# Graph attention, two layers, one core: the last six row tiles turned by the matrix engine, the peak of pw taken there, a third quarter buffer and half rows of E in the second attention

## Chip, cores, metric

One core of a Trainium2 chip. The metric is device time in microseconds (us); before and after are both the median of several executions of the whole kernel. PE is the matrix engine (TensorE), PEld its weight load, DVE VectorE, ACT ScalarE, POOL GpSimd, SP the engine whose queue issues nearly all DMAs here.

## What is computed

Two graph layers over 4096 nodes with 512 features and one 4096x4096 adjacency matrix, each followed by a residual and a layer norm.

```python
def _L0_gnn_ref(inputs, adjacency, weight, weight_u, weight_v, bias, proj_w, proj_b):
    support = (inputs @ weight).reshape(N, H, D).transpose(1, 0, 2)      # H = 4, D = 128
    f1 = jnp.einsum('hnd,hdo->hn', support, weight_u)[:, None, :]
    f2 = jnp.einsum('hnd,hdo->hn', support, weight_v)[:, :, None]
    logits = f1 + f2
    w = jnp.where(logits >= 0, logits, SLOPE * logits)
    masked = w * adjacency[None]
    mask = masked != 0
    attn = jax.nn.softmax(jnp.where(mask, masked, NEG), axis=-1) * mask
    out = jnp.einsum('hij,hjd->hid', attn, support).transpose(1, 0, 2).reshape(N, H * D)
    return out + bias + inputs @ proj_w + proj_b

def _L1_gnn_ref(x, adj, weight, bias, node_w, edge_w):
    node_att = jax.nn.softmax(x @ node_w, axis=0)
    h = x @ edge_w
    e = jnp.where(adj > 0, h @ h.T, NEG_BIG)
    combined_att = node_att * jax.nn.softmax(e, axis=1)
    return adj * combined_att @ (x @ weight) + bias

x = _layernorm(x + _L0_gnn_ref(x, adj, ...), axis=-1)
x = _layernorm(x + _L1_gnn_ref(x, adj, ...), axis=-1)
```

## The kernel before

The kernel has four stages, one after the other: `front`, `attend0`, `project1` and `attend1`. All engines run programs written by hand, in order, with semaphores between them; nothing is scheduled by a compiler, so the order of work on each engine is that of the code. The change touches `front` and `attend1`.

**front.** The input x lies in 32 row tiles of 128 rows (`NT`). Every operand of a matmul is split into a high and a low half in f16, and a product is three passes of four matmuls (`PASSES`). For tile t ACT writes the high half (`high_x`, scaled), DVE the low half (`low_x`), both into a ring of four slots (`rows`, `NR` = 4). SP then turns the two halves by DMA transposes into `xT[t]` (`turn_rows`, L269). `high_x(t)` waits until tile t - 4 has been turned, since it reuses its slot. PE multiplies `xT[t]` with `pw`, the projection weight with the identity added for the residual (`project(t, 1)`, L388), DVE takes the result out as y (`finish_y`), and SP stores y to memory between the transposes. The weight pw needs a scale of its own: its absolute maximum is taken per partition by DVE (L588) and then over the partitions by POOL (L356, `partition_all_reduce`); `power_of_two` (L707 to L710) makes the scale from it, and only then are `pw_parts` written.

For the attention keys PE makes f1 and f2 of each tile, with a folded weight (`keys`, L400, 12 matmuls of 8 columns), and ACT takes them out (`finish_keys`, L475). Keys of tile t may start when those of tile t - 2 have been taken out. `KEYS` says when: the last entry holds keys 25 to 31, one after the other, behind the projection of tile 25. When all keys are there, f1, f2, their maxima and the exponentials follow, and PE projects the last six tiles (`LATE` = 6) and then runs 32 projections with w0 (`project(t, 0)`).

**attend1.** For each row tile t of E = h h^T (32 tiles, `NC` = 8 chunks of 512 columns) only the chunks on and right of the diagonal are computed (`logits`, L1568). Each computed piece is saved (`save`, L1630), turned on PE (L1582), taken out (`unload`) and stored to `e_scratch`; the left part of a later row is loaded from there (`load_e`, L1500) into `pr[t % 2]`. For each piece DVE adds the mask `neg` and keeps a maximum (`mask_piece`, L1693); `neg` is a ring of four chunks loaded by SP (L1471) and made by POOL (L1539). After the row maximum, ACT takes the exponentials of the row in two halves (`exps`, L1620), and then the row goes in four quarters of 1024 columns: ACT makes the high half (`high`, L1651), DVE the low half (`low`, L1715), SP turns both (`turn_p`, L1489), and PE multiplies with v two row tiles later (`values(t - 2, i)`, L1595, 12 matmuls for each of 8 groups). A quarter is held in one of two buffers, so `high(t, q)` waits until quarter q - 2 has been turned:

```python
                if q >= 2:
                    act.wait_ge(pT_in[q - 2], t * 32 + 32)
                elif t:
                    act.wait_ge(pT_in[q + 2], t * 32)
```

In the loop over i = 0 to 8 of row tile t, quarters of row t - 1 are made at i = 0, 1, 5 and 7 (`HIGH_AT`) and turned at i = 1, 3, 5 and 7; at i = 6 SP stores a finished row, waits until that store has landed, and loads the next row of x1 (`rows`, L1478, L1481). `load_e(t)` stands at the head of the loop and waits until all four low quarters of row t - 2 are made, since they are read from the same buffer.

## Time and profile before

| | |
|---|---|
| median of 3 runs | 2483.58 us (2483.07 to 2484.41) |
| the profiled execution | 2479.91 us, of which the span on the core is 2478.1 us |
| granted TensorE clock over the span | 0.991 |
| PE busy | 2390.8 us (96%) |
| PEld busy | 1640.9 us (66%) |
| DVE busy | 1669.0 us (67%) |
| ACT busy | 1486.2 us (60%) |
| DMA | 395.02 MB, mean 159 GB/s |

Busy times are sums over the span of all four stages, so they say who works, not who is waited for in a stage. The times below are counted from the start of the span.

### The profile page before, as it was taken

The page shows a single profiled execution, that of the slowest core. Times are in us where ns is not written, and L with a number is a line of the kernel's source. Part 1 is how long each engine was busy: PE and PEld are TensorE (multiplying, and loading weights), DVE is VectorE, ACT ScalarE, POOL GpSimd, SP SyncE. Part 2 cuts the span into 40 slices and gives each one's busy share as a digit, 9 for nine tenths or more (in the row PEclk, how much of TensorE's full clock was granted, in tenths as well). Part 3 has the DMA queues.
Part 4 walks back from the last instruction along what each step waited for, and adds up shares of the span by engine and source line. Part 5 has one row for each costly group of instructions (what it writes and reads, how often), then busy time and mean ns, then how long its engine had stood idle before and what let it go on. Part 6 is the DMA issues. An engine that isn't in the chain of part 4 may idle for free. (4 is left out here: it accounts for less than half of the span.)

```text
span 2478.1 us, 58233 instructions
## 1 busy us (share of the span) xinstructions
PE 2390.8 (96%) x23650; PEld 1640.9 (66%) x23650; DVE 1669.0 (67%) x4731; ACT 1486.2 (60%) x2385; POOL 249.6 (10%) x305
## 2 busy tenths in 40 slices
PE   6798999999999999999999999999999999999997
PEld 3444999999999999999744445555545444444443
DVE  6568999999999999999955233333343344455553
ACT  2368888888888888878533334344454444445442
POOL 0000000000000000000000011111112122222331
PEclk9999999999999999999999999999999999999999
DMA  8776484848484848463253265565666667788885
GB/s 225 175 248 152 126 193 134 196 136 198 136 198 135 199 134 193 134 125 113 50 135 85 68 148 135 137 145 142 157 162 159 170 174 190 193 213 213 209 203 139
DMA packets 753741, 395.02 MB, mean 159 GB/s; under 512 B 485688, under 2 KB 713536, under 8 KB 751424
## 3 DMA queue, kind: packets, MB, share of 16 engines
q1 hardware_dynamic: 749232, 382.91, 62.5%
q10 hardware_dynamic: 4240, 8.39, 1.0%
q8 instruction: 185, 3.03, 0.5%
q14 instruction: 84, 0.69, 0.1%
HBM read 182.46 MB, written 91.29 MB: 110 GB/s over the span
## 5 line engine op out<-in xcount | busy, mean ns | idle before, releaser
L998 PE MATMUL bank<-xs,mask 128*128 128x129 f16 x16384 | 969.1, 220 | 21.5 <-DVE mask L1107 18.8
L998 PEld LDWEIGHTS bank<-xs,mask 128*128 128x128 bf16 x16384 | 950.3, 97 | 40.6 <-DVE mask L1107 33.0
L1036 ACT ACTIVATE sign<-f2b,f 128x512 bf16<-128x512 f32 x1024 | 671.1, 714 | 154.8 <-DVE mask L1107 150.7
L1595 PE MATMUL bank<-v,pT 128*128 128x512 f16 x3072 | 692.0, 380 | 7.3 <-DMA pT<-low_row 7.0
L1107 DVE TENSOR_SCALAR mask<-sign,qm 128x512 bf16<-128x512 bf16 x2048 | 599.3, 346 | 11.3 <-PE bank L998 0.5
L1595 PEld LDWEIGHTS bank<-v,pT 128*128 128x128 f16 x3072 | 300.6, 98 | 342.9 <-DMA pT<-low_row 10.2
L1568 PE MATMUL bank<-hT 128*128 128x512 f16 (+3 forms) x1728 | 367.1, 362 | 2.3 <-PEq L1207 2.3
L1097 DVE TENSOR_TENSOR sign<-sign,aT 128x1024 bf16<-128x1024 bf16 x512 | 349.3, 682 | 6.2 <-ACT sign L1036 6.2
L1693 DVE CUSTOM_DVE_ANT_0 pr<-bank,neg 128x512 f32<-128x512 f32 (+3 forms) x144 | 93.0, 646 | 338.1 <-PE bank L1568 337.8
L1630 ACT ACTIVATE e_row<-bank 128x512 f32<-128x512 f32 (+2 forms) x136 | 75.9, 558 | 404.5 <-DVE cmax L1693 404.4
L1715 DVE TENSOR_TENSOR low_row<-pr,high_row 128x1024 f16<-128x1024 f32 x128 | 163.7, 1280 | 227.6 <-ACT high_row L1651 227.5
L1568 PEld LDWEIGHTS bank<-hT 128*128 128x128 f16 x1728 | 166.0, 98 | 181.5 <-issue 4.6
L1539 POOL TENSOR_SCALAR neg<-neg 128x512 bf16<-128x512 bf16 x252 | 198.6, 788 | 723.8 <-DMA neg<-adj_scratch 695.0
L1651 ACT ACTIVATE high_row<-pr 128x1024 f16<-128x1024 f32 x128 | 134.3, 1052 | 148.7 <-DMA pT<-low_row 148.5
L1620 ACT ACTIVATE pr<-pr,st,small 128x2048 f32<-128x2048 f32 x64 | 133.9, 2092 | 3.2 <-DVE st L1706 2.4
L1693 DVE CUSTOM_DVE_ANT_0 pr<-pr,neg 128x512 f32<-128x512 f32 (+3 forms) x136 | 87.9, 665 | 51.6 <-POOL neg L1539 30.0
L1027 ACT ACTIVATE row_bf<-stage 128x1024 bf16<-128x1024 f32 x112 | 116.9, 1044 | 0.0
L388 PE MATMUL bank<-pw_parts,xT 128*128 128x512 f16 x384 | 93.1, 395 | 21.0 <-ACT pw_parts L470 19.4
L1244 POOL TENSOR_SCALAR neg<-neg 128x512 bf16<-128x512 bf16 x4 | 2.9, 721 | 1047.7 <-issue 1047.4
L1640 ACT ACTIVATE e_col<-bank 128x512 f32<-128x512 f32 (+2 forms) x136 | 75.4, 555 | 28.2 <-PE bank L1582 26.6
L1582 PEld LDWEIGHTS bank<-ident,e_row 128*128 128x128 f32 x496 | 62.0, 141 | 38.5 <-ACT e_row L1630 13.0
L1582 PE MATMUL bank<-ident,e_row 128*128 128x128 f32 x496 | 76.9, 274 | 10.9 <-ACT e_col L1640 5.9
(152 smaller groups left out, 1375.4 us busy)
## 6 DMA issues: line engine op xcount, KB each, us to landing
stage<-in_adj_dram SPq DMA_DIRECT2D x128, 512.0 KB, 4.8
adj_scratch<-row_bf SPq DMA_DIRECT2D x128, 256.0 KB, 3.1
neg<-adj_scratch SPq DMA_DIRECT2D x256, 128.0 KB, 2.6
e_scratch<-e_col SPq DMA_DIRECT2D x112, 256.0 KB, 2.4
y_scratch<-x_in SPq DMA_DIRECT2D x32, 256.0 KB, 3.8
f2b<-f_scratch SPq DMA_DIRECT2D x32, 256.0 KB, 4.3
y<-y_scratch SPq DMA_DIRECT2D x8, 1024.0 KB, 5.7
x_scratch<-y SPq DMA_DIRECT2D x8, 1024.0 KB, 4.3
```

Of the source, the lines that this page charges most:

```text
L998: op = nc.tensor.matmul(slot(h % 2, i), mask[:, t4, br, it * P:(it + 1) * P], xs[:, h, bass.ds(q * 4 + t4, 1), br, pt, 0:XW].rearrange("p ...
L1036: last = nc.scalar.activation(sign[:, q % 2 * 2 + u, j, :], f2b[:, h % 2, :], ACT.Sign, bias=k.f12[:, h, bass.ds(q * 4 + 2 * u + j, 1)])
L1097: nc.vector.tensor_tensor(out=both, in0=both, in1=aT[:, bass.ds(q * 4 + 2 * u, 2), :].rearrange("p j n -> p (j n)"), op=ALU.mult).then_inc ...
L1107: last = nc.vector.tensor_scalar(mask[:, t4, br, :], sign[:, q % 2 * 2 + u, j, :], 0.0, k.qm[:, br, h, bass.ds(q * 4 + t4, 1)], op, ALU.mult)
L1539: nc.gpsimd.tensor_scalar(neg[:, j, :], neg[:, j, :], -1.0, BIG, ALU.add, ALU.mult).then_inc(neg_done[j], 1)
L1568: last = nc.tensor.matmul(logit_bank[g % NB][:, cols], hT[:, a, j, t * P:(t + 1) * P], hT[:, b, j, c * IC + cols.start:(c + 1) * IC], star ...
L1582: last = nc.tensor.transpose(bank[3][:, j * P:(j + 1) * P], e_row[:, n % 2, j * P:(j + 1) * P], ident[:])
L1595: last = nc.tensor.matmul(bank[6 + t % 2][:], pT[:, g // 2, a, g % 2 * 4 + j, :], v[:, b, g * 4 + j, :], start=(g == 0 and j == 0 and a == b),
L1620: nc.scalar.activation(e, e, ACT.Exp, bias=st[:, u, 1:2], scale=k.inv_e2, accum_out=st[:, u, col:col + 1]).then_inc(s["exp_done"], 1)
L1651: nc.scalar.activation(high_row[:, q % 2, :], pr[:, u, q * QC:(q + 1) * QC], ACT.Copy).then_inc(s["hi"], 1)
L1693: nc.vector.tensor_tensor_reduce(out=row, in0=e, in1=neg[:, i % 4, cols], scale=1.0, scalar=-3.3e38, op0=ALU.add, op1=ALU.max, accum_out=c ...
L1715: nc.vector.tensor_tensor(out=low_row[:, q % 2, :], in0=pr[:, u, q * QC:(q + 1) * QC], in1=high_row[:, q % 2, :], op=ALU.subtract).then_in ...
```

## The change

In `front`: SP turns only tiles 0 to 25, and starts the high half of a tile as soon as ACT has written it. Tiles 26 to 31 are turned on PE (`turn_tile`, eight transposes of 128x128 in f16 against `ident_f16`, into two banks), between the keys, and ACT and DVE copy one bank each into `xT` (`copy_turned`). The peak of pw over partitions goes through PE: a transpose of the column of 128 maxima into one row, a maximum by DVE on one partition, and a matmul with a row of ones that spreads it again. POOL no longer has that step. In `attend1`: a third pair of quarter buffers (`third_row`), so a quarter waits for quarter q - 3; `exps(t - 1, 0)` stands behind `save` for row tiles 1 and 2; from row tile 18 on, columns 0 to 2047 of a row of E are loaded by a DMA of their own in the loop of the row tile before (`load_first`); storing a finished row (i = 4) and loading the next row of x1 (i = 8) are apart.

```diff
--- before.py
+++ after.py
...
+    def turned(t, a):
+        return bank[(4, 5, 6, 7, 0, 1)[(2 * (t - NT + LATE) + a) % 6]][:].bitcast(F16)
     def half(t, mm_, part):
...
-                sp.wait_ge(x_low, t + 1)
                 for a in range(2):
+                    sp.wait_ge((x_high, x_low)[a], t + 1)
                     sp.dma_start_transpose(xT[t][a][:], rows[:, t % NR, a, :]).then_inc(xT_in[t % NR], 16)
...
             for t in range(2, NT):
-                turn_rows(t)
+                if t < NT - LATE:
+                    turn_rows(t)
                 if t in Y_AT:
...
                                     pattern=[[-1, P]], channel_multiplier=1).then_inc(id_done, 1)
+            nc.gpsimd.memset(ones[:], 1.0).then_inc(id_done, 1)
             pool.wait_ge(pw_in, 16)
...
                                         ).then_inc(i_done, 1)
-            pool.wait_ge(w_peaked, 1)
-            nc.gpsimd.partition_all_reduce(w_peak[:, 3:4], w_peak[:, 0:1], P, RMAX).then_inc(w_maxed, 1)
             pool.wait_ge(b_in, 32)
...
+            pe.wait_ge(id_done, 2)
+            pe.wait_ge(w_peaked, 1)
+            nc.tensor.transpose(f_bank[0][0:1, 0:P], w_peak[:, 0:1], ident[:]).then_inc(peak_row, 1)
+            pe.wait_ge(id_done, 3)
+            pe.wait_ge(w_maxed, 1)
+            nc.tensor.matmul(f_bank[1][:, 0:1], ones[:], w_peak[0:1, 3:4], start=True, stop=True
+                             ).then_inc(peak_row, 1)
             for t in range(NT - LATE):
...
                     keys(key)
+            def turn_tile(t):
+                i = t - NT + LATE
+                pe.wait_ge(x_low, t + 1)
+                if i == 0:
+                    pe.wait_ge(id_done, 4)
+                if i < 3:
+                    pe.wait_ge(y_done, NT - LATE - 4 + 2 * i)
+                else:
+                    pe.wait_ge(turned_hi, i - 2)
+                    pe.wait_ge(turned_lo, i - 2)
+                for a in range(2):
+                    for j in range(KT):
+                        last = nc.tensor.transpose(turned(t, a)[:, j * P:(j + 1) * P],
+                                                   rows[:, t % NR, a, j * P:(j + 1) * P], ident_f16[:])
+                last.then_inc(turned_ps, 1)
+            turn_tile(NT - LATE)
             for key in KEYS[NT - LATE]:
+                if key + 1 < NT and key >= NT - LATE - 1:
+                    if key >= NT - LATE:
+                        turn_tile(key + 1)
                 if key >= NT - LATE:
-                    pe.wait_ge(xT_in[key % NR], key // NR * 32 + 32)
+                    pe.wait_ge(turned_hi, key - NT + LATE + 1)
+                    pe.wait_ge(turned_lo, key - NT + LATE + 1)
                 keys(key)
...
                 act.wait_ge(scaled, group_of(t) + 1)
-                if t >= NR:
+                if t >= NT - LATE + NR:
+                    act.wait_ge(turned_ps, t - NR - NT + LATE + 1)
+                elif t >= NR:
                     act.wait_ge(xT_in[t % NR], t // NR * 32)
...
                                      ).then_inc(bf_done, 1)
+            def copy_turned(t):
+                act.wait_ge(turned_ps, t - NT + LATE + 1)
+                nc.scalar.activation(xT[t][0][:].rearrange("p k n -> p (k n)"), turned(t, 0)[:, 0:KT * P], ACT.Copy
+                                     ).then_inc(turned_hi, 1)
...
                     finish_keys(key)
+                if t >= NT - LATE + NR - 1:
+                    copy_turned(t - NR + 1)
                 if t in PAIR1:
                     to_bf(PAIR1.index(t))
-            for t in range(NT - AHEAD - 2, NT - LATE + 1):
-                for key in KEYS[t]:
-                    finish_keys(key)
+            for key in KEYS[NT - LATE]:
+                if key + 2 < NT and key + 2 >= NT - NR + 1:
+                    copy_turned(key + 2)
+                finish_keys(key)
             act.wait_ge(f2_ps, 1)
...
             scales(0)
-            low_x(0)
-            low_x(1)
             dve.wait_ge(i_done, KT)
...
                                     apply_absolute_value=True).then_inc(w_peaked, 1)
-            dve.wait_ge(w_maxed, 1)
-            power_of_two(link, w_scale[:, 0:1], w_peak[:, 3:4], PEAK)
+            low_x(0)
+            dve.wait_ge(peak_row, 1)
+            nc.vector.tensor_reduce(out=w_peak[0:1, 3:4], in_=f_bank[0][0:1, 0:P], axis=AX.X, op=ALU.max
+                                    ).then_inc(w_maxed, 1)
+            low_x(1)
+            dve.wait_ge(peak_row, 2)
+            power_of_two(link, w_scale[:, 0:1], f_bank[1][:, 0:1], PEAK)
             dve.sem_inc(w_scaled, 1)
...
                     low_w(0, t - FOLD - 4)
-            for t in range(NT - LATE, NT - AHEAD):
-                prepare(t)
+            def copy_turned(t):
+                dve.wait_ge(turned_ps, t - NT + LATE + 1)
+                nc.vector.tensor_copy(xT[t][1][:].rearrange("p k n -> p (k n)"), turned(t, 1)[:, 0:KT * P]
+                                      ).then_inc(turned_lo, 1)
+            for t in range(NT - LATE, NT):
+                copy_turned(t)
+                if t + AHEAD < NT:
+                    prepare(t)
...
-            def rows(t):
-                u = t % 2
+            def store_rows(t):
+                sp.wait_ge(s["norm_done"], t + 1)
+                sp.dma_start(out_r[:, t, :], xr[:, t % 2, :]).then_inc(o_out[t % 2], 16)
+            def load_rows(t):
                 if t >= 2:
-                    sp.wait_ge(s["norm_done"], t - 1)
-                    sp.dma_start(out_r[:, t - 2, :], xr[:, u, :]).then_inc(o_out[u], 16)
-                    sp.wait_ge(o_out[u], (t - u) * 8)
-                if t < NT:
-                    sp.dma_start(xr[:, u, :], x1_r[:, t, :]).then_inc(x_in[u], 16)
+                    sp.wait_ge(o_out[t % 2], t // 2 * 16)
+                sp.dma_start(xr[:, t % 2, :], x1_r[:, t, :]).then_inc(x_in[t % 2], 16)
...
                     sp.wait_ge(s["pv"], (t - 1) * NC + 2 * q + 2)
-                for a, part in enumerate((high_row, low_row)):
-                    sp.dma_start_transpose(pT[:, q, a, :, :], part[:, q % 2, :]).then_inc(pT_in[q], 16)
+                for a, part in enumerate(halves[(t * 4 + q) % 3]):
+                    sp.dma_start_transpose(pT[:, q, a, :, :], part).then_inc(pT_in[q], 16)
...
                     sp.wait_ge(s["lo"], (t - 1) * 4)
-                sp.dma_start(pr[:, t % 2, 0:t * P], e_r[:, t, 0:t * P]).then_inc(e_in[t % 2], 16)
+                first = N // 2 if t >= APART else 0
+                sp.dma_start(pr[:, t % 2, first:t * P], e_r[:, t, first:t * P]).then_inc(e_in[t % 2], 16)
+            def load_first(t):
+                sp.wait_ge(s["lo"], (t - 2) * 4 + 2)
+                sp.dma_start(pr[:, t % 2, 0:N // 2], e_r[:, t, 0:N // 2]).then_inc(e_first[t % 2], 16)
...
                         turn_p(t - 1, i // 2)
-                    if i == 6 and t:
-                        rows(t - 1)
-            for q in range(3):
-                turn_p(NT - 1, q)
-            rows(NT - 1)
+                    if i == 4 and t >= 3:
+                        store_rows(t - 3)
+                    if i == 3 and APART <= t + 1 < NT:
+                        load_first(t + 1)
+                    if i == 8 and t:
+                        load_rows(t - 1)
+            turn_p(NT - 1, 0)
+            turn_p(NT - 1, 1)
+            store_rows(NT - 3)
+            turn_p(NT - 1, 2)
             turn_p(NT - 1, 3)
-            rows(NT)
-            rows(NT + 1)
+            load_rows(NT - 1)
+            store_rows(NT - 2)
+            store_rows(NT - 1)
             for u in range(2):
...
                 act.wait_ge(s["exp_done"], t * 2 + 1 + q // 2)
-                if q >= 2:
-                    act.wait_ge(pT_in[q - 2], t * 32 + 32)
+                if q >= 3:
+                    act.wait_ge(pT_in[q - 3], t * 32 + 32)
                 elif t:
-                    act.wait_ge(pT_in[q + 2], t * 32)
-                nc.scalar.activation(high_row[:, q % 2, :], pr[:, u, q * QC:(q + 1) * QC], ACT.Copy
+                    act.wait_ge(pT_in[q + 1], t * 32)
+                nc.scalar.activation(halves[(t * 4 + q) % 3][0], pr[:, u, q * QC:(q + 1) * QC], ACT.Copy
                                      ).then_inc(s["hi"], 1)
...
                 for i in range(NC + 1):
-                    if i == 0 and t:
+                    if i == 0 and t >= 3:
                         exps(t - 1, 0)
...
                         unload(t, i - 1)
+                    if i == 0 and 0 < t < 3:
+                        exps(t - 1, 0)
                     if i == 1 and t:
...
-                    dve.wait_ge(e_in[u], (t + 1) // 2 * 16)
+                    if t >= APART and at < N // 2:
+                        dve.wait_ge(e_first[u], (t - APART) // 2 * 16 + 16)
+                    else:
+                        dve.wait_ge(e_in[u], (t + 1) // 2 * 16)
                     e = row
```

What the code's new order is on DVE, between the peak and the scale of pw at the head of `front`. Before, the two low halves (`rows`) come first, then the peak per partition, then the four steps of the scale, which read what POOL has put into `w_peak`:

```order
L559 RECIPROCAL inv<-scale 128x2
L568 SCALAR_TENSOR_TENSOR rows<-x_in,scale,rows 128x512 x2
L588 TENSOR_REDUCE w_peak<-w_sb 128x1
L707 TENSOR_SCALAR w_scale<-w_peak 128x1
L708 RECIPROCAL w_scale<-w_scale 128x1
L709 TENSOR_SCALAR w_scale<-w_scale 128x1
L710 TENSOR_SCALAR w_scale<-w_scale 128x1
```

Now the peak comes first; the second `w_peak` row reads one row of a PSUM bank, and the scale reads the other bank:

```order
L609 RECIPROCAL inv<-scale 128x2
L636 TENSOR_REDUCE w_peak<-w_sb 128x1
L618 SCALAR_TENSOR_TENSOR rows<-x_in,scale,rows 128x512
L640 TENSOR_REDUCE w_peak<-bank 1x1
L618 SCALAR_TENSOR_TENSOR rows<-x_in,scale,rows 128x512
L767 TENSOR_SCALAR w_scale<-bank 128x1
L768 RECIPROCAL w_scale<-w_scale 128x1
```

The peak per partition moved ahead of both low halves, and the low halves fill the two places where DVE waits for PE. On PE, behind the projection of tile 25, the keys 24 to 28 before (two rows are one tile, `xT_0` and `xT_1` are its high and low half):

```order
L400 MATMUL bank<-wuv_parts,xT_0_104 128x8 x8
L400 MATMUL bank<-wuv_parts,xT_1_105 128x8 x4
L400 MATMUL bank<-wuv_parts,xT_0_106 128x8 x8
L400 MATMUL bank<-wuv_parts,xT_1_107 128x8 x4
L400 MATMUL bank<-wuv_parts,xT_0_108 128x8 x8
L400 MATMUL bank<-wuv_parts,xT_1_109 128x8 x4
L400 MATMUL bank<-wuv_parts,xT_0_110 128x8 x8
L400 MATMUL bank<-wuv_parts,xT_1_111 128x8 x4
```

The same place now, with a group of eight transposes (`rows` against the f16 identity) ahead of each of the keys from 25 on:

```order
L408 MATMUL bank<-wuv_parts,xT_0_104 128x8 x8
L408 MATMUL bank<-wuv_parts,xT_1_105 128x8 x4
L469 MATMUL bank<-ident_f_133,rows 128x128 x8
L408 MATMUL bank<-wuv_parts,xT_0_106 128x8 x8
L408 MATMUL bank<-wuv_parts,xT_1_107 128x8 x4
L469 MATMUL bank<-ident_f_133,rows 128x128 x8
L408 MATMUL bank<-wuv_parts,xT_0_108 128x8 x8
L408 MATMUL bank<-wuv_parts,xT_1_109 128x8 x4
L469 MATMUL bank<-ident_f_133,rows 128x128 x8
L408 MATMUL bank<-wuv_parts,xT_0_110 128x8 x8
L408 MATMUL bank<-wuv_parts,xT_1_111 128x8 x4
L469 MATMUL bank<-ident_f_133,rows 128x128 x8
```

The keys of a tile now stand one place behind its own transposes: the next tile's transposes are issued between them. On SP in `attend1`, the loop of row tile 28 up to the load of E for row tile 29, before:

```order
L1471 DMA neg<-adj_scratch 128x512 x4
L1489 DMA_TRANSPOSE pT<-high_row 128x8x128
L1489 DMA_TRANSPOSE pT<-low_row 128x8x128
L1471 DMA neg<-adj_scratch 128x512 x3
L1489 DMA_TRANSPOSE pT<-high_row 128x8x128
L1489 DMA_TRANSPOSE pT<-low_row 128x8x128
L1478 DMA out_dram<-xr 128x512
L1481 DMA xr<-x_scratch 128x512
L1489 DMA_TRANSPOSE pT<-high_row 128x8x128
L1489 DMA_TRANSPOSE pT<-low_row 128x8x128
L1500 DMA pr<-e_scratch 128x3712
```

The same stretch now; `pr` is the row of E, `third_row` the new buffer:

```order
L1535 DMA neg<-adj_scratch 128x512 x4
L1552 DMA_TRANSPOSE pT<-high_row 128x8x128
L1552 DMA_TRANSPOSE pT<-low_row 128x8x128
L1569 DMA pr<-e_scratch 128x2048
L1535 DMA neg<-adj_scratch 128x512 x2
L1539 DMA out_dram<-xr 128x512
L1535 DMA neg<-adj_scratch 128x512
L1552 DMA_TRANSPOSE pT<-third_row 128x8x128 x2
L1552 DMA_TRANSPOSE pT<-high_row 128x8x128
L1552 DMA_TRANSPOSE pT<-low_row 128x8x128
L1544 DMA xr<-x_scratch 128x512
L1564 DMA pr<-e_scratch 128x1664
```

The load of x1 (`xr`) moved from between the store and the last pair of transposes to behind that pair, and the load of E is two loads, 2048 columns early in the loop and the remaining 1664 at its old place.

## Rows read from the trace of the kernel before

**Rows 1.** Windows: busy us of each engine (x instructions), granted clock, DMA share, GB/s.

```profile
1450.00:2330.00 880.00, 879.70 (x4403) 435.46 (x4401) 361.53 (x894) 399.74 (x514) 193.43 (x233) 1.00 0.70 168
2330.00:2365.00 35.00, 30.37 (x132) 13.83 (x133) 17.11 (x38) 18.41 (x23) 10.01 (x10) 0.90 0.91 221
```

**Rows 2.** PE, front: start us, us, instructions [idle before <- releaser].

```profile
19.39 9.06 PE L388 MATMUL bank<-pw_parts,xT 128*128 128x512 f16 x24 [19.39 <-ACT pw_parts L470]
...
107.74 2.75 PE L388 MATMUL bank<-pw_parts,xT 128*128 128x512 f16 x12
...
128.29 0.48 PE L400 MATMUL bank<-wuv_parts,xT 128*128 128x8 f16 x12 [6.01 <-DMA xT<-rows]
128.63 4.07 PE L388 MATMUL bank<-pw_parts,xT 128*128 128x512 f16 x12
...
145.60 83.04 PE L388 MATMUL bank<-w_parts,xT 128*128 128x512 f16 x384
```

**Rows 3.** SP queue, front: all transposes of x, ns min/median/max, first and last start us.

```profile
L269 SPq DMA_TRANSPOSE xT<-rows x64: 1188/1268/2090, 11.0 to 124.9; - x64
```

**Rows 4.** Head of front: DVE and POOL timeline.

```profile
11.58 2.28 DVE L588 TENSOR_REDUCE w_peak<-w_sb 128x1 f32<-128x2048 f32 x1
17.71 0.15 DVE L707 TENSOR_SCALAR w_scale<-w_peak 128x1 f32<-128x1 f32 x1 [3.85 <-POOL w_peak L356]
...
7.62 1.68 POOL L353 TENSOR_TENSOR w_sb<-w_sb,ident 128x128 f32<-128x128 f32 x4 [5.91 <-DMA w_sb<-in_L_gnn_proj_w_dram]
17.30 0.38 POOL L356 PARTITION_ALL_REDUCE w_peak<-w_peak  x1 [8.00 <-issue]
```

**Rows 5.** ACT, front: a bank of 512 columns taken out, and keys.

```profile
29.23 0.58 ACT L502 ACTIVATE w0T<-bank 128x512 f32<-128x512 f32 x1
...
128.81 0.27 ACT L475 ACTIVATE f<-bank,inv 128x8 f32<-128x8 f32 x1 [6.22 <-PE bank L400]
```

**Rows 6.** Second attention, row tile 1: ACT and PE timeline.

```profile
1414.50 2.08 ACT L1620 ACTIVATE pr<-pr,st,small 128x2048 f32<-128x2048 f32 x1
...
1416.67 0.38 ACT L1630 ACTIVATE e_row<-bank 128x256 f32<-128x256 f32 x1
...
1427.13 0.63 PE L1582 MATMUL bank<-ident,e_row 128*128 128x128 f32 x4 [2.78 <-ACT e_col L1640]
```

**Rows 7.** Second attention, row tile 28: SP, ACT and DVE timeline.

```profile
2334.17 0.51 SPq L1500 DMA_DIRECT2D pr<-e_scratch  x1
...
2335.75 3.65 SPq L1489 DMA_TRANSPOSE pT<-high_row  x1
...
2354.82 0.58 SPq L1478 DMA_DIRECT2D out_dram<-xr  x1
2357.43 0.33 SPq L1481 DMA_DIRECT2D xr<-x_scratch  x1
...
2360.59 0.51 SPq L1500 DMA_DIRECT2D pr<-e_scratch  x1
...
2352.97 1.06 ACT L1651 ACTIVATE high_row<-pr 128x1024 f16<-128x1024 f32 x1 [6.01 <-DMA pT<-low_row]
...
2342.57 1.05 DVE L1693 CUSTOM_DVE_ANT_0 pr<-pr,neg 128x512 f32<-128x512 f32 x1 [4.19 <-DMA pr<-e_scratch]
...
2350.91 1.22 DVE L1715 TENSOR_TENSOR low_row<-pr,high_row 128x1024 f16<-128x1024 f32 x1
2354.06 1.23 DVE L1715 TENSOR_TENSOR low_row<-pr,high_row 128x1024 f16<-128x1024 f32 x1 [1.93 <-ACT high_row L1651]
```

**Rows 8.** Waits of PE from 2290 to 2478: total us, times, longest.

```profile
PE bank L1595 <- DMA pT<-low_row: 7.0, 4, 3.2
PE bank L1582 <- ACT e_row L1630: 4.9, 2, 3.8
```

**Rows 9.** DMA issues: size, median us to landing.

```profile
pr<-e_scratch SPq DMA_DIRECT2D x1, 1984.0 KB, 8.4
...
pr<-e_scratch SPq DMA_DIRECT2D x1, 1024.0 KB, 5.4
```

18 lines of the change are left out of this document (15 added, 3 removed).

## Prediction, on record before the run

> **What bounds the kernel now.** I read the windows first, then PE's timeline and waits, then, for each stretch in which PE stands, what DVE, ACT, POOL and SP did there. PE is the engine to follow: in the second attention it is busy 879.70 of 880 us between 1450 and 2330 [rows 1], and behind the last keys of the front it runs 384 matmuls in 83.04 us, 216 ns each, without a gap [rows 2]. So a change counts only where PE stands or runs at the lower clock. Three such places are touched. At the head of the front its first matmul comes at 19.39, released by `pw_parts` [rows 2]. At the end of the front tile 25 has been projected at 107.74 + 2.75 = 110.5, and the last keys begin only at 128.29, after 6.01 us of waiting for a transposed tile; the projection behind them takes 4.07 us where the earlier one took 2.75, since the clock has fallen [rows 2]. At the end of the second attention PE waits 7.0 us for `pT` and 4.9 us for saved pieces of E [rows 8], and the stretch around the second has a granted clock of 0.90 [rows 1].
>
> **Head of the front.** Before, the peak of pw per partition is taken at 11.58, behind two low halves, POOL's step is recorded at 17.30, 8.00 us after its previous instruction, and the scale begins at 17.71, DVE having stood 3.85 us [rows 4]. Now the peak may start when POOL has added the identity, 7.62 + 1.68 = 9.3 [rows 4]; I take 9.7, as the scales of x precede it, and it ends at 12.0. Then come a transpose on PE, a maximum on one partition, a matmul, and two low halves in the gaps. Four transposes of that type take 0.63 us [rows 6], so one is 0.16; a low half of 1024 columns takes 1.22 [rows 7], so one of 512 about 0.6; the small maximum I put at 0.3 and the hand-overs at 0.4 together. 12.0 + 0.2 + 0.6 + 0.3 + 0.6 + 0.3 = 14.0, so the scale begins 3.7 us earlier. What is late next is the low half of tiles 0 and 1, about 2 us, and so their transposes; SP covers half of it, as it now sends the high half first. Everything to tile 25 hangs on the scale through `pw_parts` and the low halves behind it in DVE's order. I carry the 3.7 through: bounds 1.5 (the late transposes of tile 0 hold PE) and 5 (SP runs ahead and ACT's waits for the ring shrink as well).
>
> **End of the front.** The twelve transposes of tiles 26 to 31 leave SP, 12 x 1.268 = 15.2 us of issue [rows 3]; the stretch from 110.5 to the end of the last keys, 128.29 + 0.48 = 128.8, is 18.3 us [rows 2]. In its place each tile has eight transposes on PE, one bank copied by ACT (0.58) with DVE beside it, keys (0.48) and their copy (0.27) [rows 2, 5]. The f16 transposes are not in the trace; f32 ones would be 8 x 0.16 = 1.3 [rows 6], nothing is the other bound, I take 0.6. In series with 0.4 of hand-overs that is 2.3 a tile, 14 us for six; ACT's own part is 0.85, with two high halves still to make some 7 us. One tile is turned ahead, but the first two also wait for ACT's other work, so I take 12, a gain of 6.3 us; bounds 2.3 (16 us: all in series, transposes at the lower clock) and 10.3 (8 us). The clock gives some back: PE does little in this stretch as before, and the projection now resumes sooner after it fell. Before, the loss was 4.07 - 2.75 = 1.3 [rows 2]; I put 0.7 more, bounds 0 and 3. What is queued behind `turn_tile` on PE are only keys and the last projections. The front gives 3.7 + 6.3 - 0.7 = **9.3 us** (about 4 to 13), and keeps it, since PE is dense from there on.
>
> **Start of the second attention.** `exps(0, 0)` ran at 1414.50, in a gap, while ACT had nothing to save; the piece it now waits for was saved at 1416.67 [rows 6]. With that save of under 0.4 us ahead of it, it starts about 2.4 us later, and so do the high quarters; DVE's low quarters stand ahead of the mask of the pieces that PE must turn. The wait of 2.78 us before 1427.13 [rows 6] grows by as much. For row tile 2 PE already has products of v between, so nothing. I put **-2.3 us**; bounds 0 and -4.5 (the longer pause costs clock as well).
>
> **Late rows of the second attention.** The loads of E for row tiles 28 and 29 are issued at 2334.17 and 2360.59, a cycle of 26.4 us [rows 7]. PE's own work in such a row tile is 96 matmuls of 216 ns, 20.8 us, and at most one chunk, 2.6: 23.4. So the chain, not PE, sets the pace. It runs: load, 8.4 us for the longest row [rows 9], DVE stands 4.19 for it at 2342.57; the masks; a low quarter at 2350.91; the last high quarter only at 2352.97, ACT having waited 6.01 for transposes; its low quarter at 2354.06; the store at 2354.82, the load of x1 at 2357.43 when that store has landed; the last pair of transposes; the next load [rows 7]. The third buffer lets the last quarter go when quarter 0 has been turned, not quarter 1: the low quarter can follow at 2350.91 + 1.22, 1.9 us sooner. The second load of E has 832 KB or less; 1024 KB take 5.4 [rows 9], so at least 3.0 less. The load of x1 behind the last pair takes out 2357.43 - 2354.82 - 0.58 = 2.0. 26.4 - 1.9 - 3.0 - 2.0 = 19.5 us, below 23.4. What is late next is PE, which is what is wanted; POOL's `add_bias` now stands later in its queue with the mask of the next row behind it, under cover of the load of E. The waits go, 7.0 + 4.9 [rows 8], and with them the fall of the clock, 0.10 x 35 = 3.5 us [rows 1]: 15.4 at most. The DMA share there is 0.91 [rows 1], so I do not count all of it: **14 us**, bounds 7 and 15.5.
>
> **Sum.** 9.3 - 2.3 + 14 = 21.0. From the profiled execution's 2479.91 that gives 2458.9; the median of the runs lies 3.7 above it, so 2483.58 - 21.0 = **2462.6 us**.
>
> **Rivals.** *The DMA engines become the bound in the late rows.* The same bytes in a shorter cycle: 0.91 x 26.4 is 24 us of DMA work a row tile, more than PE's 23.4. PE has two row tiles of lead to spend, which is why I give it less; if half of the 15.4 stays, the gain is 9.3 - 2.3 + 7.7, 2469 us. For it speaks that transposes were issued in 3.65 us behind a load of E and in 1.27 in the front [rows 3, 7]. *The waits only move at the end of the front.* If turning on PE, two copies and keys take as long as the DMA did, 6.3 falls away: 2469. For it: every hand-over is in series with ACT. The Trainium skill, Advanced Engine Details and Errata, section X-Bar Transpose (TRN2), holds that transposing DMAs are as fast as plain ones, which would favour this case; against it stands the wait of 6.01 us [rows 2]. *More than the sum.* Head of the front 5, its end 9, no loss at the start of the second attention: 5 + 9 - 0.7 + 15.4 = 28.7, 2455. *Slower.* From row tile 18 on, a load of 1024 KB goes out in the middle of each of 14 rows, ahead of two pairs of transposes. A transpose behind a load of E took 3.65 - 1.27 = 2.4 us more to issue [rows 3, 7]. If PE had to wait for such a pair each row, 14 x 2 x 2.4 = 67 us at the worst; it decides from 21 / 14 = 1.5 us a row, and half of the worst is 33, 2496 us. Against it: all through 1450 to 2330 the same bytes went ahead of transposes and PE did not stand [rows 1]. The Trainium skill, DMA: Bandwidth & Descriptors, section Bandwidth, asks for transfers of 1 MiB or more and so speaks against cutting the row. Here 1024 KB at 5.4 us against 1984 KB at 8.4 [rows 9] agree that halves are dearer, by about 2 us of transfer a row. *No change*: the clock eats the front's gain and the late chain keeps another bound, such as the masks.
>
> **Chances.** My case 0.58 (2456 to 2469 by itself); DMA bound late 0.17; end of the front gives nothing 0.08; more than the sum 0.07; within 0.2% 0.05; slower 0.05. 0.2%, 5 us, is about what a measurement of this kernel can tell from no change. The range for 8 in 10 reaches into both neighbours: 2454 to 2472. Faster 0.90, same 0.05, slower 0.05.
>
> **What the profile would show.** Head: the scale's first step near 14 instead of 17.71, PE's first matmul near 18. End of the front: last keys 12 us behind tile 25, the 384 matmuls starting near 136. Second attention: a wait of about 5 us in row tile 1 in place of 2.78; the loads of E for the last rows 23 us apart or less; no wait of PE on `pT` at the end. I am wrong if the second load of E or the transposes take longer than their predecessors, if the wait on the saved pieces stays, or if PE stands longer behind `copy_turned` than I count.

## The result and the profile after

The changed kernel takes **2459.29 us** (median of 4 runs, 2458.13 to 2463.64) against 2483.99 us for the kernel before, measured beside it (4 runs, 2483.07 to 2485.70): 24.7 us less, a ratio of 0.990 with a 95% interval of 0.989 to 0.992. The forecast was 2462.6. The profiled execution took 2459.44 us, with a span of 2457.6. Its windows, as [rows 1]:

```profile
1450.00:2330.00 880.00, 880.00 (x4408) 435.95 (x4406) 356.14 (x895) 401.90 (x519) 187.10 (x234) 1.00 0.71 170
2330.00:2365.00 35.00, 35.00 (x168) 16.32 (x167) 21.08 (x56) 15.64 (x18) 15.20 (x15) 1.00 0.99 226
```

PE no longer stands or slows down in the second window, and the DMA engines are 0.99 busy there (0.91 before). The front on PE, as [rows 2], with L419 the turning of w0 and L469 that of an x tile:

```profile
18.14 5.30 PE L396 MATMUL bank<-pw_parts,xT 128*128 128x512 f16 x12 [4.60 <-DMA xT<-rows]
24.82 2.76 PE L396 MATMUL bank<-pw_parts,xT 128*128 128x512 f16 x12 [1.38 <-DMA xT<-rows]
28.65 1.94 PE L419 MATMUL bank<-ident,w_sb 128*128 128x128 f32 x16 [1.07 <-DMA w_sb<-in_L_gnn_weight_dram]
...
108.51 2.75 PE L396 MATMUL bank<-pw_parts,xT 128*128 128x512 f16 x12
...
113.78 0.61 PE L469 MATMUL bank<-ident_f,rows 128*128 128x128 f16 x8
115.94 0.45 PE L408 MATMUL bank<-wuv_parts,xT 128*128 128x8 f16 x12 [1.55 <-ACT f L514]
116.25 1.01 PE L469 MATMUL bank<-ident_f,rows 128*128 128x128 f16 x8
...
122.84 0.46 PE L408 MATMUL bank<-wuv_parts,xT 128*128 128x8 f16 x12 [0.64 <-ACT f L514]
123.16 4.32 PE L396 MATMUL bank<-pw_parts,xT 128*128 128x512 f16 x12
...
140.38 83.04 PE L396 MATMUL bank<-w_parts,xT 128*128 128x512 f16 x384
```

From the end of tile 25's projection, 111.26, to the end of the last keys, 123.3, it is 12.0 us where it was 18.3. But tile 25 itself comes at 108.51 against 107.74, although the scale starts sooner, 13.57 against 17.71 in [rows 4]. Peak and scale on DVE, and POOL, which no longer touches the peak:

```profile
9.71 2.29 DVE L636 TENSOR_REDUCE w_peak<-w_sb 128x1 f32<-128x2048 f32 x1
...
13.57 0.16 DVE L767 TENSOR_SCALAR w_scale<-bank 128x1 f32<-128x1 f32 x1
...
14.21 1.27 POOL L366 TENSOR_TENSOR bias<-bias 128x512 f32<-128x512 f32 x1 [4.88 <-DMA bias<-in_L_gnn_proj_b_dram]
```

Row tile 1 of the second attention, as [rows 6], ACT and then PE:

```profile
1417.27 0.60 ACT L1705 ACTIVATE e_row<-bank 128x512 f32<-128x512 f32 x1 [1.90 <-DVE cmax L1773]
1417.76 0.38 ACT L1715 ACTIVATE e_col<-bank 128x256 f32<-128x256 f32 x1
1418.03 2.10 ACT L1695 ACTIVATE pr<-pr,st,small 128x2048 f32<-128x2048 f32 x1
...
1418.28 0.63 PE L1657 MATMUL bank<-ident,e_row 128*128 128x128 f32 x4 [1.81 <-ACT e_col L1715]
...
1424.50 0.63 PE L1657 MATMUL bank<-ident,e_row 128*128 128x128 f32 x4 [2.99 <-ACT e_col L1715]
```

One wait of 2.78 us has become two, 1.81 and 2.99. In the late rows, SP's queue looks like this, as [rows 7]:

```profile
2326.10 0.62 SPq L1544 DMA_DIRECT2D xr<-x_scratch  x1
2326.83 0.38 SPq L1564 DMA_DIRECT2D pr<-e_scratch  x1
...
2338.62 0.58 SPq L1569 DMA_DIRECT2D pr<-e_scratch  x1
...
2340.20 0.70 SPq L1539 DMA_DIRECT2D out_dram<-xr  x1
...
2349.03 0.58 SPq L1544 DMA_DIRECT2D xr<-x_scratch  x1
2349.72 0.38 SPq L1564 DMA_DIRECT2D pr<-e_scratch  x1
```

E is loaded in two parts (L1569, L1564), the store of x1's rows goes out at 2340.20 and the load into its buffer at 2349.03. Of PE's waits from 2290 to 2478, 7.0 and 4.9 us in [rows 8], this is left:

```profile
PE bank L1670 <- DMA pT<-third_row: 0.3, 1, 0.3
```

The loads of E, now cut, take 5.7 us for 1024 KB and 6.1 us for 832 KB (medians, issues from 2330 to 2365), where 1024 KB took 5.4 in [rows 9]:

```profile
pr<-e_scratch SPq DMA_DIRECT2D x2, 1024.0 KB, 5.7
...
pr<-e_scratch SPq DMA_DIRECT2D x1, 832.0 KB, 6.1
```

Where the 24.7 us came from, by PE's milestones in the two profiles: first of the 384 matmuls 145.60 to 140.38 (5.2 us sooner), first product with v 1445.0 to 1440.7 (4.3 sooner), last product 2472.2 to 2451.7 (20.5 sooner). So between these two profiles it is 5 us in the front, 1 lost behind it and 16 in the late rows; the other 4 are that the profiled execution of the kernel before, 2479.91 us, was faster than all four of the runs above. The changed kernel's profile is the latest at the 384 matmuls of seven with the same front (137.0 to 140.4, mean 138.5), so the front's usual gain is nearer 7.

### The profile page after: what moved, and what is told of

It reads as the page before. It is cut to its first block and busy times, and to the rows that moved or that the text cites. A ratio compares the mean times of both kernels' runs of the same rounds, so it can differ in the third digit from the quotient of the medians.

```text
span 2457.6 us, 58353 instructions
## 1 busy us (share of the span) xinstructions
PE 2393.1 (97%) x23701; PEld 1646.8 (67%) x23701; DVE 1666.0 (68%) x4738; ACT 1489.3 (61%) x2392; POOL 242.5 (10%) x305
## 5 line engine op out<-in xcount | busy, mean ns | idle before, releaser
L1058 PE MATMUL bank<-xs,mask 128*128 128x129 f16 x16384 | 969.2, 220 | 21.4 <-DVE mask L1167 18.6
L1058 PEld LDWEIGHTS bank<-xs,mask 128*128 128x128 bf16 x16384 | 950.4, 97 | 40.5 <-DVE mask L1167 32.9
L1614 POOL TENSOR_SCALAR neg<-neg 128x512 bf16<-128x512 bf16 x252 | 189.3, 751 | 668.8 <-DMA neg<-adj_scratch 640.0
L1796 DVE TENSOR_TENSOR low_row<-pr,high_row 128x1024 f16<-128x1024 f32 x86 | 105.6, 1232 | 126.7 <-ACT high_row L1726 126.7
L1304 POOL TENSOR_SCALAR neg<-neg 128x512 bf16<-128x512 bf16 x4 | 2.9, 713 | 1048.7 <-issue 1048.5
L1726 ACT ACTIVATE high_row<-pr 128x1024 f16<-128x1024 f32 x86 | 89.9, 1050 | 23.8 <-DMA pT<-low_row 23.5
L1796 DVE TENSOR_TENSOR third_row<-pr,third_row 128x1024 f16<-128x1024 f32 x42 | 53.0, 1262 | 55.7 <-ACT third_row L1726 55.7
L1657 PEld LDWEIGHTS bank<-ident,e_row 128*128 128x128 f32 x496 | 61.9, 141 | 34.7 <-ACT e_row L1705 9.3
```

Of the source, the lines that this page charges most:

```text
L1058: op = nc.tensor.matmul(slot(h % 2, i), mask[:, t4, br, it * P:(it + 1) * P], xs[:, h, bass.ds(q * 4 + t4, 1), br, pt, 0:XW].rearrange("p ...
L1614: nc.gpsimd.tensor_scalar(neg[:, j, :], neg[:, j, :], -1.0, BIG, ALU.add, ALU.mult).then_inc(neg_done[j], 1)
L1657: last = nc.tensor.transpose(bank[3][:, j * P:(j + 1) * P], e_row[:, n % 2, j * P:(j + 1) * P], ident[:])
L1796: nc.vector.tensor_tensor(out=low, in0=pr[:, u, q * QC:(q + 1) * QC], in1=high, op=ALU.subtract).then_inc(s["lo"], 1)
```

## The experiments

Twelve kernels, each timed in 3 to 5 rounds beside the kernel before. Runs of one kernel lie 2 to 6 us apart (one 8, another 11), so medians 3 us apart are not told from each other by the times; there the profiles must speak. Each diff is against the changed kernel, and `...` marks lines left out.

```
                                     median us (lowest, highest)  ratio to before, 95%
head undone                          2460.5 (2458.6, 2461.5)      0.990 (0.989, 0.992)
tail of the front undone             2469.8 (2469.0, 2471.2)      0.994 (0.993, 0.995)
order of the exponentials undone     2459.8 (2455.9, 2462.1)      0.990 (0.988, 0.991)
late part undone, all three edits    2473.3 (2470.4, 2476.7)      0.995 (0.994, 0.997)
  two quarter buffers only           2462.4 (2460.5, 2468.9)      0.992 (0.990, 0.994)
  whole rows of E only               2461.4 (2458.7, 2463.7)      0.990 (0.989, 0.992)
  store and load of x1 together only 2469.1 (2466.7, 2472.0)      0.994 (0.992, 0.995)
  load of x1 at step 6 only          2458.0 (2456.6, 2461.9)      0.990 (0.989, 0.991)
w0 ahead of the x transposes         2468.5 (2465.6, 2469.0)      0.993 (0.992, 0.995)
x loads later                        2461.4 (2455.0, 2466.1)      0.990 (0.989, 0.992)
x loads later, head undone           2465.6 (2463.2, 2467.5)      0.993 (0.991, 0.994)
before + tail of the front alone     2476.9 (2473.7, 2478.0)      0.997 (0.996, 0.998)
```

**The head undone.**

```diff
+            pool.wait_ge(w_peaked, 1)
+            nc.gpsimd.partition_all_reduce(w_peak[:, 3:4], w_peak[:, 0:1], P, RMAX).then_inc(w_maxed, 1)
...
+            low_x(0)
+            low_x(1)
             dve.wait_ge(i_done, KT)
...
-            power_of_two(link, w_scale[:, 0:1], f_bank[1][:, 0:1], PEAK)
+            power_of_two(link, w_scale[:, 0:1], w_peak[:, 3:4], PEAK)
```

> The changed kernel with one part undone: the peak of pw goes over the partitions in POOL again, and the two first rests of x stand ahead of the scale on DVE, as before. In the changed kernel the scale's first step starts 4.14 us earlier (13.57 against 17.71), but tile 25's first projection is 0.8 us later (108.51 against 107.74), so the head gave nothing there. Theory (in the head the matrix engine waits for transposed x and for pw from the DMA engines, which move at their limit, so an earlier scale buys nothing): 2459 us, within 1.5 of the changed kernel, tile 25's first projection at 107.5 to 109. Rival (the earlier scale gave its 3.7 us, and the longer stretch at 1.2 GHz behind it, 5.1 us at half clock instead of 1.7 up to 68 us, ate them by chance): 2462 to 2463 us.

It takes 2460.5, and tile 25's projection starts at 108.7: the theory's case in time and place. Against 2459.3 the head bought 1.2 us, which the times do not tell from nothing, and not 3.7. That the DMA engines stood at their limit in the head is not shown by this run; the next ones look at the transfers. (The "5.1 us at half clock" is what the lower clock cost: up to 68 us it was granted for 10.3 us in the changed kernel's profile and for 3.4 in that of before.)

**w0 ahead of the transposes.** Where did the 4.1 us of the scale go? First trial:

```diff
+            load_w(0, w0).then_inc(w0_in, 16)
             turn_rows(0)
             turn_rows(1)
-            load_w(0, w0).then_inc(w0_in, 16)
```

> The changed kernel with one more edit: SP issues the load of w0 (1024 KB) ahead of the DMA transposes of x tiles 0 and 1 and not behind them, so at about 8.4 us and not 16.9, in a stretch in which the DMA engines are only 0.2 to 0.6 busy. In four profiles of the new head the first projection of pw starts at 17.6 to 18.1 us against 19.4 before, but tile 3's at 33.3 to 33.5 against 32.9. Theory (the head's gain is lost between tiles 1 and 3, as the engine waits for w0, which lands 11.6 us after its issue behind the transposes): the wait of 1.1 us for w0 goes, and tile 3's first projection starts at 31 to 32 us; time 2457 to 2458.5 us. Rival (all of the head's transfers share one limit, and w0 ahead only makes tiles 0 and 1 later): tile 0's start at 19 or later, tile 3's at 33 to 34; time 2459 to 2461 us.

The theory fell, and the rival was right in direction and far too mild: tile 3 starts at 41.0 and not at 33 to 34, and the time is 9 us longer. PE's first projection (timeline), then the transposes issued from 10 to 20 us with the median time to landing, and below that the same in the changed kernel:

```profile
29.07 7.54 PE L396 MATMUL bank<-pw_parts,xT 128*128 128x512 f16 x24 [15.52 <-DMA xT<-rows]
...
xT<-rows SPq DMA_TRANSPOSE x4, 15.0
```

```profile
xT<-rows SPq DMA_TRANSPOSE x5, 7.5
```

The wait for w0 is gone, as said, but tile 0 now waits 15.5 us. Tile 0's two transposes were issued at 10.20 and 12.68 as without the edit, and landed at 23.7 and 29.0 for 17.5 and 18.1; the median over the transposes issued from 10 to 20 us is 15.0 us for 7.5. They were carried out behind w0's 1024 KB, which stood ahead of them in the same queue and landed at 20.8. The DMA time that looked free at 8 to 10 us (share 0.5 to 0.6 in the changed kernel) was not free for w0: two bias loads stood ahead of it in the queue (4.4 and 6.9 us to land in the changed kernel). The Trainium skill, DMA: Bandwidth & Descriptors, section Queues, rings and completion order, says that each DMA engine takes up a ring's descriptors in order; the trace agrees (23.7 behind 20.8).

**The loads of x later.**

```diff
             for kt in range(KT):
                 high_w(1, kt)
-            load_x(3)
             for t in range(2, NT):
                 high_x(t)
...
+                if t == 4:
+                    load_x(3)
                 if t in LOAD_AT:
...
-LOAD_AT = (2, 6, 10, 14, 18)
+LOAD_AT = (5, 7, 10, 14, 18)
```

> The changed kernel with one more edit: ACT issues the loads of x tiles 8 to 11 and 12 to 15 (1024 KB each) behind the high halves of tiles 4 and 5, so at about 24 and 30 us, and no longer at 14.4 and 16.6 us. The trace of the changed kernel shows packets of 256 B of the transposes moving at 50 to 170 per us from 20 to 24 us, while the loads' packets of 2048 B move at 106 to 185 per us beside them, and at 775 to 978 per us from 28 to 30 us, when no load runs. Theory (the earlier scale also sends these two loads out 4.1 us earlier, 14.4 for 18.5, and there they take the DMA engines from the transposes of tiles 0 to 2 and from w0, so that tile 3 is projected no sooner): tile 1's first projection at 21 to 22 us for 24.8, tile 3's at 29 to 31 for 33.3; time 2455 to 2457. Rival (not the loads but the number of the transposes' small packets, or w0's load, bounds the head): tile 3's at 32.5 or later; time 2459 to 2461.

The later loads went out at 24.4 and 26.0 us (24 and 30 expected), with the next one at 26.8. PE in the head, and below the DMA queues from 20 to 24 us: q1 is SP's (transposes, w0), q10 ACT's (loads of x); packets, MB and the time that the packets took, as a share of the window of 16 engines. First with the later loads:

```profile
17.92 7.48 PE L396 MATMUL bank<-pw_parts,xT 128*128 128x512 f16 x24 [4.48 <-DMA xT<-rows]
25.24 1.91 PE L419 MATMUL bank<-ident,w_sb 128*128 128x128 f32 x16
...
34.69 3.71 PE L396 MATMUL bank<-pw_parts,xT 128*128 128x512 f16 x11 [2.10 <-DMA xT<-rows]
...
q1 hardware_dynamic: 1933, 1.14, 126.3%
```

and in the changed kernel:

```profile
q10 hardware_dynamic: 616, 1.23, 91.7%
q1 hardware_dynamic: 548, 0.13, 15.3%
```

While ACT's loads run, the two queues move almost the same number of packets, 548 and 616, and from 22 to 24 us exactly the same, 344 and 344; but a packet of a transpose has 256 B and one of a load 2048, so the transposes get a tenth of the bytes. With the loads taken away, 1.14 MB (transposes and w0) go through SP's queue in place of 0.13. The same section of the Trainium skill has the DMA engines go round between the queues packet by packet; the equal counts agree. Start of a tile's first projection on PE, as a mean where several kernels have the same front (number of profiles in brackets; "old head" is the kernel before, the head undone and the tail alone):

```
                          tile 0   tile 1   tile 2   tile 3   tile 4   tile 8   tile 25
before                      19.4     25.7     30.3     32.9     36.4     52.7     107.7
old head (3 profiles)       19.4     25.8     30.5     33.1     36.8     53.2     107.7
changed front (7 profiles)  17.9     24.7     30.7     33.3     36.1     51.9     106.9
  lowest, highest        17.6-18.1 24.5-24.8 30.2-31.1 32.8-33.7 35.8-36.3 50.2-53.4 105.2-108.5
x loads later               17.9     22.7     27.2     29.8     34.7     51.9     107.5
x loads later, head undone  19.4     25.6     30.3     32.9     42.0     61.1     116.2
```

With the loads later tile 3 comes 3.5 us sooner: this part of the theory holds. The time does not follow. The loads, now three within 3 us, hold up tile 4 (2.10 us above), and the clock is at half from 35.9 to 39.3 and from 42.7 to 46.2 us, so that by tile 8 all is gone. What the clock takes here can be read across the profiles of this front: tile 8 starts 14.0 us behind tile 4 where the clock did not fall between them (one profile), 15.5 where it fell once for 3.4 us (four), and 17.2 where it was low for 6.9 (two), as it is with the loads later. The forecast of 2455 to 2457 failed; the median of 2461.4 is no better than the changed kernel. The profiled execution was the slowest of five (2466.1; the fastest took 2455.0, the lowest time of all), so where the faster ones kept their gain is not shown.

**The loads of x later, head undone.** The same edit of the loads, together with the head's edit of above.

> The same later loads of x, with the peak of pw through POOL and the two first rests of x ahead of the scale, as before. Theory (with the loads out of the way, the head's 4.1 us are worth their price, as the scale is then what the matrix engine waits for): tile 3's first projection 3 to 4 us later than with the new head and the later loads, 33 us; time 3 to 4 us above that kernel. Rival: tile 3's first projection within 1 us of that kernel's, and the head is worth nothing in either order of loads.

Tile 3 at 32.9 against 29.8: here the scale decides, and the head is worth 3.1 us. The rival fell. In time it is 4.2 us, but in the profiles most of the difference is tile 4 (42.0 against 34.7), which waits 6.40 us for the same burst of loads:

```profile
42.03 3.60 PE L398 MATMUL bank<-pw_parts,xT 128*128 128x512 f16 x8 [6.40 <-DMA xT<-rows]
```

**The tail of the front undone.** `turn_tile` and its two copies go, and SP turns all tiles:

```diff
-                if t < NT - LATE:
-                    turn_rows(t)
+                turn_rows(t)
...
-            turn_tile(NT - LATE)
...
-                    pe.wait_ge(turned_hi, key - NT + LATE + 1)
-                    pe.wait_ge(turned_lo, key - NT + LATE + 1)
+                    pe.wait_ge(xT_in[key % NR], key // NR * 32 + 32)
```

> The changed kernel with one part undone: tiles 26 to 31 of x are transposed by DMA again. Theory (the stretch behind tile 25 was set by DMA transposes, and the matrix engine's own transposes shortened it from 18.3 to about 12 us): 2465 us, 5 to 6 above the changed kernel, the last keys about 18 us behind tile 25's last projection. Rival (the stretch was shortened because the earlier scale or the order of the preparation let the tiles' transposes go out earlier): 2459 to 2461 us, the last keys 12 to 14 us behind.

The waits come back. The last keys end 16.5 us behind the end of tile 25's projection (125.9 and 109.5), where it was 18.3 before and 12.0 in the changed kernel:

```profile
119.05 0.48 PE L407 MATMUL bank<-wuv_parts,xT 128*128 128x8 f16 x12 [6.27 <-DMA xT<-rows]
...
125.43 0.48 PE L407 MATMUL bank<-wuv_parts,xT 128*128 128x8 f16 x12 [4.99 <-DMA xT<-rows]
```

The mechanism is the theory's, the price is not: 10.5 us, not 5 to 6. And 1.8 of the 6.3 us that the stretch lost do not come back with the DMA transposes. This kernel keeps one thing that the kernel before has not, the high half sent as soon as it is written; no run undoes that alone, so whether it is the 1.8 is open. The 384 matmuls start at 143.9, 5.4 us behind the mean of the seven profiles of the changed front (138.5, from 137.0 to 140.4). The other 5 lie where the code is the same. The windows from 1380 to 1450 of this kernel (first) and of the changed one (second), PE alone, with the granted clock at 0.95 and 1.00:

```profile
1380.00:1450.00 70.00, 59.72 (x297) 0.95 0.44 112
```

```profile
1380.00:1450.00 70.00, 59.73 (x313) 1.00 0.54 131
```

Two falls of 3.4 us at half clock cost 3.4 there, and late 3 us of waits for transposed quarters appear (1.98 and 1.02), which the changed kernel has not.

**The tail alone.** From the other side, the kernel before with this part only. It also sends the high halves early, as the changed kernel does, and has its order of the very last stores. The diff is against the kernel before:

```diff
...
-                sp.wait_ge(x_low, t + 1)
                 for a in range(2):
+                    sp.wait_ge((x_high, x_low)[a], t + 1)
...
-                turn_rows(t)
+                if t < NT - LATE:
+                    turn_rows(t)
...
+            turn_tile(NT - LATE)
...
-                    pe.wait_ge(xT_in[key % NR], key // NR * 32 + 32)
+                    pe.wait_ge(turned_hi, key - NT + LATE + 1)
+                    pe.wait_ge(turned_lo, key - NT + LATE + 1)
```

> Of the change only one part: x tiles 26 to 31 turned by the matrix engine; peak of pw, order of the exponentials, quarter buffers, rows of E and of x1 as before. Taking this part away from the changed kernel cost 10.5 us, of which its profile shows 5.5 in the front and the rest behind it. Theory A (the part is worth its 5.5 us in the front, and the rest was the clock's and the late rows' own scatter): 2477.5 to 2479.5 us against 2484 before. Theory B (it is worth 10 whatever else is changed): 2473 to 2475 us.

2476.9 against 2484.1: 7.3 us, 0.6 beyond theory A's range and 2 short of B's. Its 384 matmuls start at 138.8 against 145.6. So the part is worth 5.4 us in the front by its undoing and 6.8 by itself. The 10.5 us of its undoing hold some 3 of clock and 3 of late waits in the profile; that these are scatter is not shown, since all four runs lie within 2469.0 to 2471.2, and why they had them is open.

**The exponentials first again.**

```diff
-                    if i == 0 and t >= 3:
+                    if i == 0 and t:
                         exps(t - 1, 0)
...
-                    if i == 0 and 0 < t < 3:
-                        exps(t - 1, 0)
```

> The changed kernel with one part undone: in row tiles 1 and 2 of the second attention the exponentials of the row tile before stand ahead of the eviction of e's row again. In the changed kernel the matrix engine waits there 1.81 and 2.99 us for e columns and rows, against one wait of 2.78 before, but before had 3.4 us at half clock at 1428 to 1432, which the changed kernel has not. Theory (the two waits are the price of the new order): 2457.3 us, 2 below the changed kernel, and the fall of the clock does not come back; if it comes back, 2459. Rival (the new order takes away a wait that comes later in row tiles 1 to 3): 2461 us.

2459.8. The wait is 2.79 again, and the fall of the clock came back behind it (1421.5 to 1424.9): 12 matmuls in 4.44 us for 2.75.

```profile
1420.72 0.63 PE L1657 MATMUL bank<-ident,e_row 128*128 128x128 f32 x4 [2.79 <-ACT e_col L1715]
1421.19 4.44 PE L1643 MATMUL bank<-hT 128*128 128x512 f16 x12
```

The new order costs 2.0 us of waiting (1.81 + 2.99 against 2.79), and between these two profiles the clock gave 1.7 back. The time, 0.5 us above the changed kernel's, fits the theory's second case (2459 if the fall comes back) and does not rule out the rival's 2461; no later wait of row tiles 1 to 3 is seen to go with the new order. The order by itself does not keep the clock up: of the 11 profiles with the new order four fell between 1420 and 1435 us (the tail undone, whole rows, x1 together, x loads later), of the three with the old one all three (before at 1428.4, this one, the tail alone). That may be chance or a tendency; the runs do not tell.

**The late part undone, and its edits one at a time.** The three edits, in this order: `halves`, E's rows, x1's rows.

```diff
-                for a, part in enumerate(halves[(t * 4 + q) % 3]):
+                for a, part in enumerate(halves[q % 2]):
...
-    LEFT, APART = NC, 18
+    LEFT, APART = NC, 99
...
-                    if i == 4 and t >= 3:
-                        store_rows(t - 3)
...
-                    if i == 8 and t:
+                    if i == 6 and t:
+                        if t >= 3:
+                            store_rows(t - 3)
                         load_rows(t - 1)
```

> The changed kernel with the late part undone: two quarter buffers, whole rows of E loaded in every row tile, and the store and the load of the rows of x1 together at one place of the row tile. The order of the exponentials stays. Theory (the late row tiles were bound by the cycle of quarter buffer, DMA transpose and rows of E, and the three edits together took 14 to 16 us off it): 2474 to 2475 us, waits of 3 us for transposed quarters and for e's row back in row tiles 25 to 29. Rival (part of the late gain came from the front, by another phase of the clock or of the transfers): 2465 to 2470 us.

> The changed kernel with two quarter buffers instead of three; the halves of E and the early rows of x1 stay. All three late parts together were worth 14 us (2473.3 against 2459.3). Theory (one cycle from buffer to buffer, 26.4 us long before, against 23.4 us of matrix work in a row tile; the three parts take 1.9, 3.0 and 2.0 us off it, and only what is over 23.4 costs): the cycle stays at about 21.4 us, under the matrix engine's, so 2459 to 2461 us. Rival (each part has its own share of the gain whatever the others do, the third buffer most of it): 2464 us or more.

> The changed kernel with whole rows of E loaded in every row tile, as before; three quarter buffers and the early rows of x1 stay. Theory (the cycle, as above, is 22.5 us with the whole rows, close under the matrix engine's 23.4): 2459 to 2462 us, small waits at most. Rival (the two loads of 1984 KB, 8.4 us each with the DMA engines 0.91 busy, are what makes the quarters late, and the halves bring most of the gain): 2465 us or more.

> The changed kernel with the store and the load of the rows of x1 together at step 6 of a row tile, as before, instead of at 4 and 8; three quarter buffers and the halves of E stay. Theory (the cycle is 21.5 us): 2459 to 2461 us. Rival (the load of x1's rows ahead of the transposes of the quarters makes them late by itself): 2463 us or more.

All three undone cost 14.0 us (2473.3, 0.7 below the theory's range and well above its rival's). One at a time: 3.1 (buffers), 2.1 (rows of E), **9.8** (rows of x1), together 15.0. The first two are small and at the edge of what the times tell from nothing: 2462.4 lies between its theory's 2461 and its rival's 2464, 2461.4 within its theory's range. The third, 2469.1 for 2459 to 2461, refutes the theory; it meets its rival's 2463 or more, and the last kernel below tests the rival's mechanism. From the timelines: the mean distance of the loads of E of row tiles 28 to 31 on SP; the time from the load of row tile 25 to that of row tile 31, six cycles; PE's time for each of the last row tiles (from its first product with v to the next one's); and the stretch from the first product of row tile 26 to the last of all:

```
                   E loads apart  25 to 31   row tiles 26 to 31 on PE            stretch
before                 27.4        162.7     24.4  29.1  21.5  24.7  25.1  20.5       145.3
changed                24.4        150.6     23.0  22.2  21.5  20.7  21.2  20.5       129.2
late part undone       27.0        163.9     27.0  24.3  28.4  20.7  23.6  20.5       144.5
  two buffers          25.2        154.1     23.0  22.2  22.7  21.5  22.1  20.5       132.0
  whole rows of E      25.0        151.9     23.0  22.2  21.5  20.8  23.6  20.5       131.6
  x1 together          25.7        159.7     23.0  24.4  25.8  22.4  23.9  20.5       139.9
  x1 loaded at 6       24.4        150.3     23.0  22.2  21.5  20.7  21.0  20.5       128.9
```

The cycle of the loads is 24.4 us in the changed kernel, not 19.5, and each edit took 0.8, 0.6 and 1.3 off the mean over the last three cycles, 2.7 together where all three took 2.6. Over the six cycles from 25 to 31 the undone edits cost 3.5, 1.3 and 9.1 us, 13.9 together, and all three at once 13.3: close to the 3.1, 2.1, 9.8 and 14.0 of the times. The last three cycles miss most of what x1's rows cost, as that chain had lost 5 us before it reached row tile 28.

PE needs less for these row tiles than any cycle, 23.0 down to 20.5 us, so it uses up a lead. The lead is the time from the landing of a quarter's transposes to PE's first product with it. In the changed kernel it is 11.3 us for the first quarter of row tile 25, 6.2 for that of 29, 2.3 for that of 30, and for the third quarter of 30 nothing is left: the wait of 0.3 us. With x1's rows together it is 10.0 and 3.4 for 25 and 29, and nothing for all four quarters of 30. So the lead lasts almost exactly as long as the changed kernel needs it, and what the chain loses beyond that PE loses too.

With x1's rows together SP's queue reads:

```profile
2326.24 0.59 SPq L1539 DMA_DIRECT2D out_dram<-xr  x1
2329.61 0.33 SPq L1544 DMA_DIRECT2D xr<-x_scratch  x1
2330.04 3.30 SPq L1552 DMA_TRANSPOSE pT<-third_row  x2
2333.45 0.51 SPq L1564 DMA_DIRECT2D pr<-e_scratch  x1
```

The store ends its issue at 2326.83, and SP stands until 2329.61 for its landing, 2.8 us here and about 1.9 in the other late row tiles, 12.4 us in six waits from 2290 to 2478, with the last transposes and the next load of E queued behind. PE's waits of [rows 8] return in part:

```profile
PE bank L1657 <- ACT e_row L1705: 4.3, 2, 2.4
PE bank L1670 <- DMA pT<-low_row: 2.4, 3, 1.4
PE bank L1670 <- DMA pT<-third_row: 1.4, 2, 0.9
```

**The load of x1 at step 6, the store at 4.** Is it SP's standing, or the load's place?

```diff
-                    if i == 8 and t:
+                    if i == 6 and t:
                         load_rows(t - 1)
```

> The changed kernel with the store of the rows of x1 at step 4 as now, but their load at step 6 again, ahead of the last pair of transposes and of the next load of E. With both at step 6 the time was 2469 us, and SP stood 2.0 to 2.8 us in every late row tile between the store and the load, which has to wait for the store's landing in the same buffer. Theory (this standing of SP, with transposes queued behind it, is what the early store removes): 2459 to 2461 us. Rival (the load's transfer of 256 KB ahead of transposes and of E is what costs): 2466 us or more.

2458.0, and 128.9 us for the stretch: it is the standing, and the rival fell. With two steps between store and load (4.6 to 5.7 us from the end of the one's issue to the start of the other's) SP no longer waits for the landing in the late row tiles, and where the load goes then does not matter. It is the lowest median of all, but 1.3 us are within the scatter.

## Why the prediction held, and where it did not

The time came out 3.3 us below the forecast, and the places and the directions were right: a scale that starts sooner, a shorter end of the front, a longer wait in row tile 1, late rows without waits. The sum, 21.0, met 24.7, and two of its terms were off in opposite directions: the head gave 1.2 where 3.7 was carried through, and the start of the second attention shows no loss where 2.3 was counted. That they nearly cancel is luck.

- **Head, 3.7 us.** The scale started at 13.57 (14.0 forecast) and PE at 18.14 (18), as foreseen. The step that failed is "Everything to tile 25 hangs on the scale ... I carry the 3.7 through". PE had been released by `pw_parts` [rows 2], but transposes and w0 were close behind, and an earlier scale let ACT run on to its next two loads of x, 14.4 and 16.6 us for 18.5 and 20.7 before. They took turns with the transposes, and tile 1's two landed at 21.5 and 24.8 for 18.6 and 19.0. The gain was 1.5 us at tile 0 and nothing at tile 3; in time 1.2 us, in profiles 0.8 at tile 25, both below the lower bound of 1.5. With those loads out of the way the same edit moved tile 3 by 3.1 us.
- **End of the front, 6.3.** The stretch is 12.0 us as computed, so the rival by which the waits only move fell; the eight transposes of a tile take 0.61 us at full clock (0.6 forecast) and 1.01 at half. The front's milestones with and without the part say 5.4 to 6.8, the time with the part alone 7.3. The stretch itself grows by 4.5 us when the DMA transposes return, so 6.3 may hold 1.8 of the earlier high halves. The 384 matmuls were forecast near 136 and start at 137.0 to 140.4: the front as a whole gave about 7 us (145.6 to 138.5) and not 9.3, and what is missing is the head.
- **Clock, -0.7.** From the start of the projection behind the last keys to the 384 matmuls it is 17.2 us in the changed profile (15.7 to 17.7 in the seven), 17.0 before. So 0.2 was measured, and 0.7 too is less than this scatter.
- **Start of the second attention, -2.3.** The wait rose from 2.78 to 4.80, 2.0 us, nearly as forecast. The time does not show it: with the old order it is 2459.8 against 2459.3. In the two profiles compared the clock gave 1.7 back, which the forecast had not; that this holds for the other runs is not shown. The bounds reached to 0.
- **Late rows, 14.** 14.0 by undoing, 16.1 between the profiles. The size was right, for a partly wrong reason: the cycle fell to 24.4 us and not to 19.5, and "23 us apart or less" was missed. Of the terms, 1.9, 3.0 and 2.0 became 0.8, 0.6 and 1.3, or a sixth of 3.5, 1.3 and 9.1 over six cycles. The second load of E was to take at least 3.0 less than 8.4 us and took 6.1, so 2.3 less. The rival's mechanism, that the DMA engines become the bound, fits the rest. Over the three cycles from row tile 28 to 31 the kernel before (first) and the changed one (second) have these windows:

```profile
2334.20:2416.30 82.10, 78.23 (x369) 36.10 (x367) 41.02 (x103) 34.55 (x38) 26.95 (x28) 0.96 0.88 209
```

```profile
2326.80:2400.10 73.30, 73.30 (x361) 34.69 (x360) 41.72 (x104) 37.18 (x41) 27.15 (x27) 1.00 0.99 235
```

The DMA engines are busy for 0.88 of 27.4 us and for 0.99 of 24.4, both times 24.1 us a row tile, close to the rival's 24: the changed kernel has next to no idle DMA time left. It did no harm, because PE had the lead that the rival named as its weakness, and that lead ends where the kernel does.

- **Slower rival.** Two loads of E a row held nothing up from 1450 to 2330: PE is busy 880.00 of 880 us.

## What to carry to other kernels

Before an earlier step is counted as a gain, ask what else it sends off earlier: here the loads that its engine issues next took turns, packet by packet, with the transfers that the gain needed. A queue that waits for its own store to land before it loads into the same buffer holds up all that stands behind; here two steps between store and load gave 9.8 us, more than a third buffer and halved loads together (3.1 and 2.1). And a chain slower than the matrix engine costs nothing while there is a lead to spend, so compare their paces over the stretch that is left, and read the lead itself: here 11 us at row tile 25 were just enough.

## What the runs showed of the hardware

- Two DMA queues with work at the same time moved about as many packets each: 548 packets of 256 B (a transpose's) against 616 of 2048 B in 4 us, 344 against 344 in the last two of them. Transposes of x issued from 10 to 20 us landed 15.0 us after their issue (median of four) with a load of 1024 KB ahead of them in their queue, and 7.5 (median of five, the last behind such a load) in the changed kernel, with loads of the other queue beside them; three issued from 20 to 24 us with the x loads later took 3.4.
- POOL's reduction over partitions takes 0.38 us, but POOL stands 8 us ahead of it, coming from an elementwise step, and 12 on the way back (7.93 and 12.09 here, 8.00 and 11.32 before), waiting for nothing that the profile shows. With the head undone:

```profile
17.21 0.38 POOL L366 PARTITION_ALL_REDUCE w_peak<-w_peak  x1 [7.93 <-issue]
29.68 1.27 POOL L368 TENSOR_TENSOR bias<-bias 128x512 f32<-128x512 f32 x1 [12.09 <-issue]
```

- In the changed kernel the biases are added at 14.21, as soon as they have landed, as no reduction stands ahead.
- The same front's code reached its 384 matmuls between 137.0 and 140.4 us in seven profiles. It goes with how long the granted clock stood at 1.2 GHz ahead of them: 13.7 us in the earliest, 17.1 in three that came at 137.4 to 138.7, and 20.5 in three at 138.6 to 140.4. The window from 20 to 52 us (PE alone) shows a clock of 1.00 in the earliest (first), and of 0.89 with the x loads later (second), as in the changed kernel.

```profile
20.00:52.00 32.00, 29.08 (x150) 1.00 0.90 236
```

```profile
20.00:52.00 32.00, 29.89 (x142) 0.89 0.95 242
```
